# Two bank sets and a schedule of its own for the last group of a quantised feed-forward layer

**Trace summary.** One profiled execution on the slowest core, in us unless ns is written; L12 is line 12 of the kernel. 1 busy time (PEld: TensorE's weight loads), 2 busy tenths in 40 slices (PEclk: granted clock), 3 DMA queues, 4 the chain that ended last, 5 costly groups with the idle time before them and its releaser, 6 DMA issues.

```text
span 2091.9 us, 32044 instructions
## 1 busy us (share of the span) xinstructions
PE 1745.0 (83%) x11087; PEld 1305.1 (62%) x11098; DVE 1382.7 (66%) x2551; ACT 895.6 (43%) x1951; POOL 571.3 (27%) x574
## 2 busy tenths in 40 slices
PE   6896778799997899999999997896116999977875
PEld 2464656466674588888888884474103788845653
DVE  5986758599996655566555556697885322246785
ACT  3430127288884333333333330495332344334664
POOL 0003222332321345554445531231103200012111
PEclk9977889999997899999999998998556999988997
DMA  6000000010001343433433310000002000010000
GB/s 274 1 0 6 0 0 2 21 30 0 0 0 33 84 114 105 105 110 103 114 112 105 105 45 0 3 1 26 0 0 81 1 0 0 0 81 0 11 11 20
DMA packets 25967, 89.27 MB, mean 43 GB/s; under 512 B 5348, under 2 KB 5862, under 8 KB 23974
## 3 DMA queue, kind: packets, MB, share of 16 engines
q1 hardware_dynamic: 25894, 88.31, 13.9%
HBM read 85.16 MB, written 2.62 MB: 42 GB/s over the span
## 4 chain that ended last, share of the span: by engine, by line
PE 70%; DVE 17%; ACT 7%; issue 4%; POOL 1%; DMA 1%; DVEq 0%; ACTq 0%; SPq 0%; POOLq 0%
PE ps L2051 17%; PE ps L2067 9%; PE ps L326 5%; PE ps L1069 5%; PE ps L2385 4%; PE ps L2366 4%; PE ps L683 4%; PE ps L1100 3%; PE ps L1078 3%; ACT WORK L1242 2%; PE ps L1119 2%; PE ps L751 1%; PE ps L310 1%; PE ps L1604 1%; PE ps L701 1%
## 5 line engine op out<-in xcount | busy, mean ns | idle before, releaser
L2051 PE MATMUL ps<-hT_all,moe_cut 128*128 x1536 | 379.9, 396 | 1.4 <-DVE WORK L1925 1.4
L2051 PEld LDWEIGHTS ps<-hT_all,moe_cut 128*128 128x128 f32 x1536 | 280.5, 189 | 60.5 <-issue 1.8
L1242 ACT ACTIVATE WORK<-WORK 128x64 f32<-128x64 f32 (+1 forms) x896 | 250.5, 362 | 18.2 <-DVE WORK L1157 18.1
L2091 POOL TENSOR_TENSOR moe_cut<-bits,ones 128x512 fp32r<-128x512 f32 (+1 forms) x128 | 138.5, 1082 | 271.0 <-PE ps L2067 202.6
L2067 PEld LDWEIGHTS ps<-moe_cut,moe_in_cut 128*128 128x128 f32 x1536 | 200.6, 189 | 18.0 <-issue 4.1
L2067 PE MATMUL ps<-moe_cut,moe_in_cut 128*128 128x256 f32 x1536 | 204.0, 282 | 5.8 <-DVE moe_in_cut L1947 5.8
L1947 DVE TENSOR_TENSOR moe_in_cut<-WORK,moe_in_cut 128x512 fp32r<-128x512 f32 x128 | 143.2, 1119 | 87.9 <-ACT moe_in_cut L1986 87.9
L1069 PE MATMUL ps<-WORK 128*128 128x512 f32 x320 | 169.1, 615 | 11.4 <-POOL WORK L1288 8.9
L1986 ACT CAST moe_in_cut<-WORK 128x512 fp32r<-128x512 f32 x128 | 79.5, 621 | 208.2 <-DVE WORK L1944 208.2
L1940 DVE TENSOR_TENSOR WORK<-WORK 128x512 f32<-128x512 f32 x128 | 88.6, 692 | 117.8 <-ACT WORK L1984 110.3
L1984 ACT ACTIVATE WORK<-ps 128x512 f32<-128x512 f32 x128 | 76.5, 597 | 166.7 <-PE ps L2051 165.3
(11 more groups left out here) (386 smaller groups left out, 3514.0 us busy)
## 6 DMA issues: line engine op xcount, KB each, us to landing
WORK<-moe_wT SPq DMA_DIRECT2D x128, 256.0 KB, 3.9
bits<-moe_weights SPq DMA_DIRECT2D x64, 384.0 KB, 4.2
WORK<-w_in SPq DMA_DIRECT2D x4, 1024.0 KB, 7.0
LATE<-w3f SPq DMA_DIRECT2D x1, 3072.0 KB, 11.5
ctx<-ctx_in SPq DMA_DIRECT2D x1, 2048.0 KB, 17.3
LATE<-f SPq DMA_DIRECT2D x1, 2048.0 KB, 22.5
ctxT<-ctxT_in SPq DMA_DIRECT2D x1, 2048.0 KB, 29.9
out<-x SPq DMA_DIRECT2D x4, 512.0 KB, 2.6
```

What stands on the lines that cost most here:

```text
L1242: ins = act.activation(row_of, row_of, ACT.Exp, bias=att_max[:, k % 4, a:a + 1])
L2051: ins = pe.matmul(ps[:, bank, :], cut[:, a, first:first + P], hT_parts[b][:, c, bass.ds(at, N)], start=(c == 0 and (a, b) == (0, 1)), stop ...
L2091: pool.tensor_tensor(high, moe_slot[n][:, part], ones[:, 0:1].to_broadcast([P, width]), ALU.mult)\
```

**Starting point.**

- median of 3 runs: 2094.58 us (2090.6 to 2094.72)
- profiled execution, its own time: 2093.77 us
- its span: 2091.9 us
- TensorE busy: 1745.0 us (83%)
- VectorE busy: 1382.7 us (66%)
- ScalarE busy: 895.6 us (43%)
- GpSimd busy: 571.3 us (27%)
- granted TensorE clock, mean: 0.901

**Task.**

```python
def activation_quant(x):
    s = 127 / clip(max(abs(x), axis=-1), 1e-5)
    return clip(round(x * s), -128, 127) / s

def weight_quant(w):
    s = 1.0 / clip(mean(abs(w)), 1e-5)
    return clip(round(w * s), -1.0, 1.0) / s

def bit_linear(x, w):
    return einsum('bsh,oh->bso', activation_quant(x), weight_quant(w))

h = silu(bit_linear(x, w_gate)) * bit_linear(x, w_up)      # 256 -> 1024
h = rms_norm(h, ln_weight)
x = x + bit_linear(h, w_down)                              # 1024 -> 256
```

**Change tried.** The pipeline loop stops one slot earlier on VectorE, ScalarE and TensorE (`range(G + 1)` for `range(SLOTS3)`, with SLOTS3 = G + 3); what was left of slots G+1 and G+2 is written out in an order of its own. In group 3 the tiles alternate between two sets of four banks: gate and up products of tiles 0 and 2 go to banks 4 to 7 and their transposes and down product to banks 0 to 2; for tiles 1 and 3 it is the other way round. `weighted` writes to a new pair of buffers, `bit_w`, in place of `bit_in`; it waits for `inner_product` and no longer for `squared`, in all groups. GpSimd's loop is as it was. The working area grows by 4 words a partition.

```diff
+        bit_w = take(2, I3)
+        def gate_banks(g, j):
+            return 0 if g == G - 1 and j % 2 == 1 else 4
+        def up_banks(g, j):
+            return gate_banks(g, j) + 2
+        def turned_banks(g, j):
+            return 0 if g == G - 1 and j % 2 == 0 else 4
...
             def inner_product(g, j):
                 n = g * GB + j
                 if n >= 2:
-                    dve.wait_ge(S["bit_inT_psum"], n - 1)
+                    dve.wait_ge(S["bit_ssq_ready"], n - 1)
...
             def weighted(g, j):
-                inner = bit_in[:, j % 2, :]
-                dve.wait_ge(S["bit_ssq_ready"], g * GB + (j + 1))
-                dve.tensor_tensor(inner, inner, wide_of("ln3"), ALU.mult).then_inc(o.sem, o.one())
+                inner, n = bit_w[:, j % 2, :], g * GB + j
+                if n >= 2:
+                    dve.wait_ge(S["bit_inT_psum"], n - 1)
+                dve.wait_ge(S["bit_in_ready"], n + 1)
+                dve.tensor_tensor(inner, bit_in[:, j % 2, :], wide_of("ln3"), ALU.mult).then_inc(o.sem, o.one())
...
-            for k in range(SLOTS3):
+            for k in range(G + 1):
...
+            weighted(G - 2, 3)
+            added(G - 2, 2)
+            clipped(G - 2, 3)
+            inner_product(G - 1, 0)
+            weighted(G - 1, 0)
+            added(G - 2, 3)
+            inner_product(G - 1, 1)
+            clipped(G - 1, 0)
+            weighted(G - 1, 1)
+            inner_product(G - 1, 2)
+            clipped(G - 1, 1)
+            added(G - 1, 0)
+            weighted(G - 1, 2)
+            inner_product(G - 1, 3)
+            clipped(G - 1, 2)
+            added(G - 1, 1)
+            weighted(G - 1, 3)
+            clipped(G - 1, 3)
+            added(G - 1, 2)
+            added(G - 1, 3)
...
+            inner_turned(G - 2, 2)
+            squared(G - 2, 3)
+            bit_turned(G - 1)
+            gate(G - 1, 0)
+            inner_scaled(G - 2, 3)
+            squared(G - 1, 0)
+            inner_turned(G - 2, 3)
+            gate(G - 1, 1)
+            squared(G - 1, 1)
+            inner_scaled(G - 1, 0)
+            gate(G - 1, 2)
+            inner_turned(G - 1, 0)
+            squared(G - 1, 2)
+            inner_scaled(G - 1, 1)
+            gate(G - 1, 3)
+            inner_turned(G - 1, 1)
+            squared(G - 1, 3)
+            inner_scaled(G - 1, 2)
+            inner_turned(G - 1, 2)
+            inner_scaled(G - 1, 3)
+            inner_turned(G - 1, 3)
...
             def gates(g, j):
-                else:
-                    pe.wait_ge(S["bit_inT_ready"], n - 1)
-                wide_product(g, j, 4, gate)
+                elif n <= LAST:
+                    pe.wait_ge(S["bit_inT_ready"], n - 1)
+                elif n == LAST + 1:
+                    pe.wait_ge(S["lin_ready"], lin_done(g, "added1"))
+                else:
+                    pe.wait_ge(S["bit_inT_ready"], n - 2)
+                wide_product(g, j, gate_banks(g, j), gate)
...
             def ups(g, j):
-                else:
+                elif n <= LAST:
                     pe.wait_ge(S["x_done"], B * 9 + n - 1)
-                wide_product(g, j, 6, up)
+                elif n > LAST + 1:
+                    pe.wait_ge(S["bit_in_ready"], n - 1)
+                    pe.wait_ge(S["x_done"], B * 9 + n - 2)
+                wide_product(g, j, up_banks(g, j), up)
...
+            bit_turn(G - 1)
+            downs(G - 2, 2)
+            gates(G - 1, 0)
+            ups(G - 1, 0)
+            inner_turn(G - 2, 3)
+            gates(G - 1, 1)
+            ups(G - 1, 1)
+            downs(G - 2, 3)
+            gates(G - 1, 2)
+            ups(G - 1, 2)
+            inner_turn(G - 1, 0)
+            downs(G - 1, 0)
+            gates(G - 1, 3)
+            ups(G - 1, 3)
+            inner_turn(G - 1, 1)
+            downs(G - 1, 1)
+            inner_turn(G - 1, 2)
+            downs(G - 1, 2)
+            inner_turn(G - 1, 3)
+            downs(G - 1, 3)
```

More of the change, by code:

```diff
@@ L141, in decoder @@
         bits, BITS_AT = place("bits", [P, W3F_N], BF16)
-        WORK_N = 14960
+        WORK_N = 14964
         WORK, WORK_AT = place("WORK", [P, WORK_N])
@@ L2615, in inner_product @@
                 if n >= 2:
-                    dve.wait_ge(S["bit_inT_psum"], n - 1)
+                    dve.wait_ge(S["bit_ssq_ready"], n - 1)
                 dve.wait_ge(S["bit_gated"], g * GB + (j + 1))
                 dve.wait_ge(S["bit_gu_psum"], 2 * (g * GB + j) + 2)
-                dve.scalar_tensor_tensor(bit_in[:, j % 2, :], flat(ps[:, 6:8, :]), bit_up_a[:, g % 2, j:j + 1],
+                up_bank = up_banks(g, j)
+                dve.scalar_tensor_tensor(bit_in[:, j % 2, :], flat(ps[:, up_bank:up_bank + 2, :]), bit_up_a[:, g % 2, j:j + 1],
                                          bit_gate[:, j % 2, :], ALU.mult, ALU.mult).then_inc(S["bit_in_ready"], 1)
             def weighted(g, j):
-                inner = bit_in[:, j % 2, :]
-                dve.wait_ge(S["bit_ssq_ready"], g * GB + (j + 1))
-                dve.tensor_tensor(inner, inner, wide_of("ln3"), ALU.mult).then_inc(o.sem, o.one())
+                inner, n = bit_w[:, j % 2, :], g * GB + j
[3 more added lines that the diff above has]
+                dve.tensor_tensor(inner, bit_in[:, j % 2, :], wide_of("ln3"), ALU.mult).then_inc(o.sem, o.one())
                 dve.wait_ge(o.sem, o.now())
@@ L2645, in added @@
                 xb = x[:, g * GB + j, :]
-                dve.scalar_tensor_tensor(xb, ps[:, 6, 0:D], bit_down_a[:, j:j + 1], xb, ALU.mult, ALU.add)\
+                dve.scalar_tensor_tensor(xb, ps[:, turned_banks(g, j) + 2, 0:D], bit_down_a[:, j:j + 1], xb, ALU.mult, ALU.add)\
                     .then_inc(S["x_done"], 1)
@@ L2759, in gate @@
                 act.wait_ge(S["bit_gu_psum"], 2 * (g * GB + j) + 1)
-                act.activation(bit_gate[:, j % 2, :], flat(ps[:, 4:6, :]), ACT.Silu, scale=bit_gate_a[:, g % 2, j:j + 1])\
+                bank = gate_banks(g, j)
+                act.activation(bit_gate[:, j % 2, :], flat(ps[:, bank:bank + 2, :]), ACT.Silu, scale=bit_gate_a[:, g % 2, j:j + 1])\
                     .then_inc(S["bit_gated"], 1)
@@ L2768, in inner_scaled @@
             def inner_scaled(g, j):
-                inner = bit_in[:, j % 2, :]
+                inner = bit_w[:, j % 2, :]
                 act.wait_ge(S["bit_clipped"], g * GB + (j + 1))
@@ L2775, in inner_turned @@
                 act.wait_ge(S["bit_inT_psum"], g * GB + (j + 1))
-                act.activation(flat(bit_inT[:, j % 2]), flat(ps[:, 4:6, :]), ACT.Identity, bias=round_down)\
+                bank = turned_banks(g, j)
+                act.activation(flat(bit_inT[:, j % 2]), flat(ps[:, bank:bank + 2, :]), ACT.Identity, bias=round_down)\
                     .then_inc(S["bit_inT_ready"], 1)
@@ L2912, in wide_product @@
                 ins.then_inc(S["bit_gu_psum"], 1)
+            LAST = (G - 1) * GB
             def gates(g, j):
@@ L2940, in inner_turn @@
                 else:
-                    pe.wait_ge(S["bit_inT_ready"], n)
+                    pe.wait_ge(S["bit_inT_ready"], n - 1)
                 for f in range(FC3):
-                    ins = pe.transpose(ps[:, 4 + f // 4, (f % 4) * T:(f % 4 + 1) * T], bit_in[:, j % 2, f * P:(f + 1) * P],
-                                       ident)
+                    ins = pe.transpose(ps[:, turned_banks(g, j) + f // 4, (f % 4) * T:(f % 4 + 1) * T],
+                                       bit_w[:, j % 2, f * P:(f + 1) * P], ident)
                 ins.then_inc(S["bit_inT_psum"], 1)
@@ L2954, in downs @@
                 else:
-                    pe.wait_ge(S["x_done"], B * 9 + n)
+                    pe.wait_ge(S["x_done"], B * 9 + n - 1)
                 for f in range(FC3):
-                    ins = pe.matmul(ps[:, 6, 0:D], bit_inT[:, j % 2, f, :], down[:, f, :], start=(f == 0),
-                                    stop=(f == FC3 - 1))
+                    ins = pe.matmul(ps[:, turned_banks(g, j) + 2, 0:D], bit_inT[:, j % 2, f, :], down[:, f, :],
+                                    start=(f == 0), stop=(f == FC3 - 1))
                 ins.then_inc(S["bit_down"], 1)
```

**After the run.** Faster: a run takes 0.55% less time than it did.

The kernel after the change takes 2083.67 us (median of 9 runs, 2076.32 to 2088.99) against 2094.58 us before (median of 9 runs, 2086.95 to 2104.84). The ratio is 0.9945 with a 95% interval of 0.9927 to 0.9963, so it is faster by 11.5 us (7.7 to 15.3). One of the 19 runs of the kernel before that stand beside the last two experiments took 2957.57 us at a granted clock of 0.549, and no ratio uses it.

A forecast was written before the change was run, and what follows sets the result against it. The prediction took a chain of dependences, not an engine, as the bound: last SiLU near 2065, 7.5 us earlier, then about 14 us, ending at 2079 to 2080 for 2088.8, 9.5 us saved; 2085.0 us predicted, range 2081.5 to 2088.5.

The forecast's parts named there:

- Nothing changes ahead of the tail: Up to about 2045 us the order of work stays as it is, so no change was expected there.
- The tail is bound by a chain, not by an engine: After about 2045 us dependences bind: TensorE busy 10.8 of 17 us, later no engine more than 6 of 18.
- With two bank sets a tile costs what its busiest engine, VectorE, does: 5.0 us: Last group's tiles: VectorE's product, weighting, maximum, small operations and addition make about 5.0 us, against 7.7 us a tile before.
- the walk through the written orders: Following the engines' written orders with the listed durations puts the last SiLU near 2065, 7.5 us earlier.
- The last tile loses the 3.1 us before its weighting and gets back about 1 us: Behind the last SiLU: 3.1 us saved, about 1 us returned in queues, about 14 us to the end, from 16.1.
- 7 us if TensorE stays at the half clock, 11 if it runs at full: Whole saving by TensorE's clock, around the expected 9.5 us; a granted 0.64 hinted at the half clock.
- The rival, a pace of 7.7 us a tile under the new orders: Written orders hold each tile behind its neighbour, rescaling 2 us later: about 2096; within 0.2% given 0.1, slower 0.03.

The follow-up runs named there:

- the last two experiments: Kernel after without own buffers for the weighted rows: ratio 0.9956; kernel before with own buffers but the wait for the sum of squares kept: ratio 1.0008.

**Why the prediction was right.**

The forecast was 2085.0 us in a range of 2081.5 to 2088.5, faster by 9.5 us; measured were 2083.67 us, faster by 11.5 us (7.7 to 15.3), and in one profile of each kernel the stretch that the change rewrites was 9.3 us shorter (43.7 us before, 34.4 after, from the last group's transposes of quantised rows to the end of the last addition; it is called the tail here). The direction and size came out; one of its steps, what sets a tile's pace, was wrong.

**The main cause** is the new order in which the engines take the last group's four tiles, together with a second set of banks. Banks and orders without the new buffers had a tail of 33.6 us for 43.7 before, and a time 0.44% under that of before (ratio 0.9956, 0.9942 to 0.9971). With banks and buffers but the old orders the tail was 38.2 us, 4 us longer than with everything. The new buffers for the weighted rows are a second way to a part of the same gain: alone, under the old orders, they had a tail of 38.4 us, and added to banks and orders they shortened it no further. The mechanism is plainest at tile 3. In the old order its gate product stood behind tile 1's down product, and so behind the whole rescaling, transposing and evicting of tile 1: its SiLU started 11.3 us after tile 2's before (2061.43 to 2072.76). This is the kernel before between the two SiLUs (L2760), with tile 1's rescaling (L2771), transposes (L2943), eviction (L2776) and down product (L2957), and the gate and up products (L2910):

```profile
2061.43 1.12 ACT L2760 ACTIVATE WORK<-ps,WORK 128x1024 f32<-128x1024 f32 x1 [0.17 <-PE ps L2910]
...
2064.89 1.24 ACT L2771 ACTIVATE WORK<-WORK 128x1024 f32<-128x1024 f32 x1 [2.34 <-DVE WORK L2640]
...
2066.18 1.97 PE L2943 MATMUL ps<-const,WORK 128*128 128x128 f32 x8 [0.92 <-ACT WORK L2771]
...
2068.19 1.11 ACT L2776 ACTIVATE WORK<-ps,WORK 128x1024 bf16<-128x1024 f32 x1 [0.33 <-PE ps L2943]
...
2069.36 1.89 PE L2957 MATMUL ps<-bits,WORK 128*128 128x256 bf16 x8 [1.21 <-ACT WORK L2776]
...
2071.04 2.54 PE L2910 MATMUL ps<-bits,WORK 128*128 128x512 bf16 x7
...
2072.76 1.11 ACT L2760 ACTIVATE WORK<-ps,WORK 128x1024 f32<-128x1024 f32 x1 [3.45 <-PE ps L2910]
```

Under the old orders the distance was still 8.1 us with the new buffers alone and 8.75 us with buffers and banks. In the new order the gate product stands ahead of tile 1's transposes, and the distance is 5.7 us (6.0 without the new buffers).

| kernel | tail, us | granted clock in it | TensorE busy in it, us |
|---|---|---|---|
| before | 43.7 | 0.77 | 25.1 |
| buffers, wait kept, old orders | 44.4 | 0.77 | 25.8 |
| buffers, old orders | 38.4 | 0.86 | 22.8 |
| buffers and banks, old orders | 38.2 | 0.81 | 24.8 |
| banks and new orders, no new buffers | 33.6 | 0.90 | 22.6 |
| all (the change) | 34.4 | 0.84 | 24.1 |
| all, wait kept | 33.6 | 0.90 | 22.6 |
| all, half the maximum | 34.4 | 0.84 | 24.0 |

Point by point:

- *Nothing changes ahead of the tail.* Right. Up to the tail the last layer took 1.8 us less in the profile after, but both lengths came up with and without the change: the whole change but for one wait took 207.8 us, as long as the kernel before (207.5), and the old orders with new buffers and the old wait took 205.9 us. 1.4 us of the difference are a piece of TensorE's work, eight transposes of 1.97 or of 1.09 us among it.
- *The tail is bound by a chain, not by an engine.* Right: over the tail of the kernel after no engine was busy more than 24.1 of 34.4 us (TensorE), and with the maximum cut in half, which took 2.2 us off VectorE's 22.9, the tail stayed at 34.35 us.
- *With two bank sets a tile costs what its busiest engine, VectorE, does: 5.0 us.* This step failed, though 5.2 us was measured. VectorE was not the busiest engine: over the tail TensorE was busy 24.1 us, VectorE 22.9 and ScalarE 22.4, and over the four SiLUs VectorE and ScalarE were busy 12.1 of 15.6 us each. With 0.5 us less of VectorE's work a tile the SiLUs still spanned 15.6 us. What sets the pace is a chain that goes from engine to engine along their written orders. A stretch of the chain of waits of the kernel after shows it (start, us, what; pieces of 0.05 us and less are left out):

```profile
2057.70 1.29 DVE WORK L2633
2059.01 1.15 ACT WORK L2803 x2
2060.16 1.14 ACT WORK L2809
2061.34 1.11 PE ps L3013 x8
2062.47 1.12 ACT WORK L2815
2063.64 1.47 PE ps L3027 x8
2065.11 2.98 PE ps L2971 x8
2068.10 0.89 PE ps L3013 x8
2069.01 1.11 ACT WORK L2815
2070.12 1.03 ACT WORK L2803 x2
2071.16 1.14 ACT WORK L2809
2072.34 1.11 PE ps L3013 x8
```

  It is tile 1's product (L2633) and its squares (L2803), tile 0's rescaling (L2809), which ScalarE's list has behind them, tile 0's transposes (L3013), eviction (L2815) and down product (L3027), tile 3's gate and up products (L2971), tile 1's transposes and eviction, and then tile 3's squares and tile 2's rescaling and transposes. Neither the weighting nor the maximum stands in this stretch, but they are close: with the wait for the squares put back, the chain ran through both of tile 0 and of the last tile, and the SiLUs spanned 16.1 us. The forecast put the last SiLU 7.5 us earlier, and counted from the tail's start it came 7.3 us earlier. From the first SiLU at 2049.58 us three tiles of 5.0 us give 2064.6, and the walk through the written orders "near 2065", so the record doesn't tell which of the two carried the forecast; that VectorE's sum of 5.0 us lay so near the chain's 5.2 was luck.
- *The last tile loses the 3.1 us before its weighting and gets back about 1 us.* The size was right: 2.0 us less from the last SiLU to the end (14.0 for 16.1). The cause is not the buffers alone: either part does it. The buffers under the old orders had 14.2 us, and banks and orders without them 13.1. Before, ScalarE took the squares of tile 3 only after it had rescaled and evicted tile 2; this is ScalarE's timeline of the kernel before:

```profile
2073.77 1.23 ACT L2771 ACTIVATE WORK<-WORK 128x1024 f32<-128x1024 f32 x1
2076.19 1.11 ACT L2776 ACTIVATE WORK<-ps,WORK 128x1024 bf16<-128x1024 f32 x1 [1.19 <-PE ps L2943]
2077.20 1.05 ACT L2765 ACTIVATE WORK<-WORK 128x1024 f32<-128x1024 f32 x1
```

  Tile 3's product was ready at 2075.24 and its squares (L2765) started 2.0 us later. The new order puts them ahead of tile 2's rescaling, and then even a weighting that waits for them starts as early as VectorE is free: with the whole change and the wait put back, VectorE did not idle for the squares of tile 3 at all.
- *7 us if TensorE stays at the half clock, 11 if it runs at full.* Borne out in kind: with the new orders the tail was 33.6 us twice at a granted 0.90 and 34.4 us twice at 0.84, and the longer ones are those with fewer waits.
- *The rival, a pace of 7.7 us a tile under the new orders.* It did not come; the pace was 5.2.

What stays open: the new buffers alone, under the old orders, timed 10.7 us faster (7.1 to 14.5), which can't be told from the 11.5 us of the whole change, and their tail was only 5.3 us shorter. The mean granted clock of the whole executions was 0.9035 with them and 0.8998 in the runs before beside them, and in the 19 runs of the kernel before 0.001 of it goes with some 2 us (2104.87 us at 0.896, 2089.76 at 0.903; an estimate). So a good part of the timed gain goes with the clock, of which the tail (0.86 for 0.77) is one part; what raised the rest isn't shown, and the 11.5 us of the whole change may hold such a part too. The attribution above rests on the tails, one profile each. Whether the new orders would do with one set of four banks was not tried, nor was the order of one engine changed without the others'.

**What to carry to other kernels.**

At the drain of a software pipeline look at the list of each engine before adding buffers: a second bank set under the old lists gave 0.2 us beside the new buffers, and new lists with it 4 us more. Ask of each product of the next tile what stands ahead of it in its own queue, and put it ahead of the steps of an earlier tile that still wait for others. Before pricing a tile by its busiest engine, follow the chain through the queues; an idle time of 8.6 us ahead of one instruction can be taken away by a buffer or by an order, and the two gains are largely the same one: the tail was 5.3 us shorter by buffers alone, 10.2 us by banks and orders alone, and 9.3 us by all of them.

**What the runs showed of the hardware.**

A tiny GpSimd operation can take as long as VectorE's instruction beside it. The addition of an epsilon to 128x1 elements takes 0.19 us, but in the kernel before it took 1.23 us when it began just after VectorE's 128x1024 multiplication of two operands in SBUF and ended with it (timeline of the kernel before):

```profile
2053.29 1.23 DVE L2625 TENSOR_TENSOR WORK<-WORK,wide 128x1024 f32<-128x1024 f32 x1 [1.22 <-ACT WORK L2765]
2053.33 1.23 POOL L3025 TENSOR_TENSOR WORK<-WORK,epsilons 128x1 f32<-128x1 f32 x1 [5.12 <-ACT WORK L2765]
```

In the kernel after, where the weighting no longer starts at the instant the squares are done, the same operation took 0.19 us four times of five, beside the last 0.07 us of the multiplication or beside other operations, such as the maximum (one SBUF input), or none. The fifth time it began 0.65 us into the multiplication, took 0.61 us and ended with it:

```profile
2055.02 0.19 POOL L3116 TENSOR_TENSOR WORK<-WORK,epsilons 128x1 f32<-128x1 f32 x1 [6.55 <-ACT WORK L2803]
2055.12 1.22 DVE L2643 TENSOR_REDUCE WORK<-WORK 128x1 f32<-128x1024 f32 x1
...
2059.58 1.22 DVE L2641 TENSOR_TENSOR WORK<-WORK,wide 128x1024 f32<-128x1024 f32 x1
...
2060.23 0.61 POOL L3116 TENSOR_TENSOR WORK<-WORK,epsilons 128x1 f32<-128x1 f32 x1 [4.41 <-ACT WORK L2803]
```

The Trainium skill, page "SBUF — State Buffer", section "SBUF: two separate sides", says that the port pair shared by VectorE and GpSimd is an exclusive lock held for the whole instruction, and that a VectorE operation with two SBUF inputs takes it; the 1.23 and 0.61 us against 0.19 us agree. It cost the kernel before nothing, as the maximum behind it took longer than GpSimd's two operations.

TensorE's clock changed between two levels within the tail, and the same eight transposes took 1.09 us at the full 2.4 GHz and 1.97 us at 1.2 GHz. The last ones before the change ran at the lower level after 4.85 us without a product (2083.26 us). The two kernels with the longest tails (43.7 and 44.4 us) had the lowest granted clock in them, 0.77, and all others 0.81 to 0.90, but not in the order of their tails: 0.86 with 38.4 us, 0.84 with 34.4. What the clock gives back can be read where the waits are alike: TensorE was busy 22.6 us in the tails of 33.6 us and 24.1 in that of 34.4, and 25.1 us in that of before.

The Trainium skill, page "Perfetto Trace Analysis", section "Matmul Optimizations", advises to use all eight PSUM banks for more parallelism between instructions. The runs here put a condition to it: with the old orders a second set of four gave the tail 0.2 us. With the new orders its share can't be told, as they were not run without it.
